# A transformer tower on one core: how the row of negated maxima reaches the scores

## The chip, the cores and the metric

The kernel runs on one core of a Trainium2 chip. The metric is the device time of one execution in microseconds (us). A core has TensorE (PE in the profile; PEld is its weight load), VectorE (DVE), ScalarE (ACT), GpSimd (POOL), SyncE (SP) and 16 DMA engines. Each engine runs its own instruction stream in order and waits on semaphores.

## The reference

An encoder with 4 heads of 4 layers each over 4 sequences of 512 tokens with 128 features, then one attention and one mixture of 16 experts. 16 (head, layer) pairs times 4 sequences make 64 units, and these take most of the time:

```python
def run_head(hp):
    wq, bq_, wk, bk_, wv, bv_, wo, bo_, g, b = hp
    x = enc_input
    for l in range(L):
        xn = _layernorm(x, g[l], b[l])
        q = xn @ wq[l] + bq_[l]
        k = xn @ wk[l] + bk_[l]
        v = xn @ wv[l] + bv_[l]
        scores = jnp.einsum('bqd,bkd->bqk', q, k) * scale
        scores = jnp.where(mask3 == 0, NEG_INF, scores)
        a = jax.nn.softmax(scores, axis=-1)
        o = jnp.einsum('bqk,bkd->bqd', a, v) @ wo[l] + bo_[l]
        x = x + o
    return x
```

Layer norm's scale and shift and all biases are folded into the weights: `g` holds Wq and Wk in one matrix, `wvo` Wv and Wo, and feature 0 of the normalised input `z` is a one that carries the biases.

## The kernel before

A unit (g, b) is pair g on sequence b, numbered n = 4g + b. The kernel is written by hand: one block of code per engine, each calling its own `step(g, j)` for j = 0 to 3, with waits by count on semaphores. `run_steps` (L261) runs pairs -1 and 0, a loop over pairs 1 to 14, and pair 15. In one step several units are in work at once (`unit(g, j, ahead)`): `now` has its scores and exponentials, `last` the rest of its product with the values, `nxt` its rough scores and maxima, `nxt2` is transposed and projected, `nxt3` and `nxt4` are normalised.

What a unit goes through:

- `project` (L402): T = g x z into the PSUM bank `TB`. The operands are split into a high and a low part (`zh`, `zl`, `g_hi`, `g_lo`), so a product of full precision takes three matmuls. ScalarE writes the high part `th` (L681), VectorE the low part `tl` (L896). There are two buffers of each, by the parity of the sequence.
- `rough_scores` (L374): four products of `th` and `zh` only, 128 queries each, into two banks in turn; queries are in the partitions. VectorE's `maxima` (L841) takes the maximum of each query over its 512 keys, in bf16, into column c of `mcol`. The third rough score waits for the first maximum, the fourth for the second.
- `inject` (L411): the softmax needs each query's maximum subtracted, and in the real scores (L348) the queries lie along the free dimension. Row 0 of `zh` is all ones, so minus the maxima as row 0 of the right operand does it. Four products of a column of `mcol` with the negated identity `negident` add the negated maxima to row 0 of `TB`; ScalarE writes that row of `th` anew (L668); only then VectorE computes `tl`.
- `scores` (L348): for each of the four blocks of 128 keys three matmuls, `zh` x `th` (L356), `zh` x `tl` (L357) and `zl` x `th` (L358); ScalarE writes the exponentials `prob` (L642).
- `times_values` (L360, matmuls L369), over two steps; VectorE adds the result to `X` (L885, `x_updated`).

TensorE's order within a step (L460 to L494): at j = 2 `fold_2` of the next pair's weights; scores(now, 0), times_values(last, 2), rough_scores(nxt, 0), turn_z(nxt2) (four transposes, L390), rough_scores(nxt, 1), times_values(last, 3), rough_scores(nxt, 2 and 3), scores(now, 1), at j = 1 `fold_1` (L427), scores(now, 2), inject(nxt) (L416), values(nxt2) (L398), scores(now, 3), times_values(now, 0 and 1), project(nxt2). A full-precision product of 128 columns shows as two loads and two matmuls, so `values` and one call of `times_values` have eight of each. At j = 1 `values` also waits for `w1_copied`, ScalarE's copy of fold_1's result (L631).

VectorE's order (L862 to L915): at j = 2 `low_weights` (L837, L839), the four maxima of nxt, `X` of last, `zl` of nxt2, `tl` of nxt, `z` of nxt3, statistics of nxt4. SyncE issues the next pair's weight loads (`load_pair`, L298; five DMAs, behind a wait for `w_ready`) and, in pair -1, the copies of `X` for the other heads (L318), each behind a wait for `x_ready`.

## Time and profile before

| | |
|---|---|
| median of 3 runs | 794.79 us (794.66 to 795.33) |
| profiled execution, span | 791.8 us |
| TensorE busy | 97%, weight loads 83% |
| VectorE, ScalarE, GpSimd busy | 76%, 55%, 18% |
| DMA, mean rate | 15 GB/s |
| granted TensorE clock | 1.000 of full speed |

The span runs from the first to the last instruction; 3.0 us of the median lie outside it. The pairs' loop takes from about 40 to 680 us; the attention and the experts follow. Starts of matmuls and weight loads are recorded, ends of matmuls are modelled, so distances between starts say more than busy times. In the timeline a weight load starts while the matmul before it still runs, unless it waits for something.

### The profile page before, as it was taken

What the parts mean: (1) busy time and instruction counts of PE and PEld (TensorE: products, weight loads), DVE (VectorE), ACT (ScalarE), POOL (GpSimd) and SP (SyncE); (2) the same over time, 40 slices, a digit from 0 to 9 for tenths busy, and PEclk for the clock granted to TensorE, in tenths of its full rate; (3) what the DMA queues carried; (4) which work ended last, traced back from release to release, by engine and by line L of the source; (5) the groups of instructions that cost most, each with busy time, mean ns of one, the idle gap of its engine ahead of it and who ended that gap; (6) DMA issues with size and microseconds to landing.
All of it is one profiled execution on the core that took longest, in us unless ns stands there. A gap on an engine that the chain in (4) does not pass through costs nothing.

```text
span 791.8 us, 17078 instructions
## 1 busy us (share of the span) xinstructions
PE 767.9 (97%) x5035; PEld 653.5 (83%) x5035; DVE 601.4 (76%) x2251; ACT 439.4 (55%) x783; POOL 141.6 (18%) x275
## 2 busy tenths in 40 slices
PE   4899999999999999999999999999999999989998
PEld 3688888888888888888888888888888888867886
DVE  7978777777777777777777777777777778886896
ACT  2365555555555555555556555555555555556752
POOL 4132211111111111111111111111111108131000
PEclk9999999999999999999999999999999999999999
DMA  6210000000000000000000000000000000000000
GB/s 195 87 47 14 2 15 0 13 0 13 0 13 0 13 0 13 0 13 0 13 0 13 0 13 0 13 0 10 3 1 13 0 0 1 1 1 1 15 20 20
DMA packets 14694, 11.49 MB, mean 15 GB/s; under 512 B 1648, under 2 KB 12464, under 8 KB 14512
## 3 DMA queue, kind: packets, MB, share of 16 engines
q1 hardware_dynamic: 14432, 10.71, 4.4%
q10 hardware_dynamic: 240, 0.52, 0.2%
q8 instruction: 11, 0.18, 0.1%
q14 instruction: 11, 0.09, 0.0%
HBM read 7.02 MB, written 1.05 MB: 10 GB/s over the span
## 4 chain that ended last, share of the span: by engine, by line
PE 89%; DVE 9%; issue 1%; POOL 1%; ACT 0%; DMA 0%; SPq 0%; DVEq 0%
PE bank L369 27%; PE bank L398 9%; PE bank L382 8%; PE bank L358 7%; PE bank L356 7%; PE bank L357 7%; PE bank L390 3%; PE bank L416 2%; PE bank L583 2%; PE bank L584 2%; PE bank L407 2%; PE bank L409 2%; PE bank L408 2%; PE bank L585 2%; PE bank L427 1%; DVE stats L854 1%
## 5 line engine op out<-in xcount | busy, mean ns | idle before, releaser
L369 PEld LDWEIGHTS bank<-val,prob 128*128 128x128 f32 x2048 | 257.9, 191 | 14.1 <-ACT prob L642 0.3
L848 DVE CUSTOM_DVE_ANT_0 bank<-bank,key_mask 128x512 f32<-128x512 f32 x256 | 173.9, 709 | 119.3 <-PE bank L382 119.0
L369 PE MATMUL bank<-val,prob 128*128 128x129 f32 x2048 | 259.3, 275 | 0.0
L642 ACT ACTIVATE prob<-bank,key_bias 128x512 f32<-128x512 f32 x256 | 175.9, 687 | 103.7 <-PE bank L358 94.6
L382 PE MATMUL bank<-zh,th 128*128 128x512 f32 x256 | 117.0, 487 | 1.5 <-ACT th L681 0.8
L356 PE MATMUL bank<-th,zh 128*128 128x512 f32 x256 | 108.8, 425 | 0.0
L681 ACT ACTIVATE th<-bank,some_key 128x512 fp32r<-128x512 f32 x64 | 44.0, 688 | 111.5 <-PE bank L409 111.5
L358 PE MATMUL bank<-th,zl 128*128 128x512 f32 x256 | 101.0, 395 | 0.0
L357 PE MATMUL bank<-tl,zh 128*128 128x512 f32 x256 | 100.6, 393 | 0.0
L1139 POOL TENSOR_TENSOR veps<-mv,eps_in 128x4 f32<-128x4 f32 x64 | 13.0, 203 | 461.4 <-DVE mv L859 461.4
L398 PE MATMUL bank<-wvo,zT 128*128 128x128 f32 x512 | 76.0, 293 | 1.2 <-ACT zT L660 1.2
L885 DVE SCALAR_TENSOR_TENSOR X<-bank,rsum,X 128x128 f32 (+1 forms) x240 | 67.6, 344 | 9.2 <-DVE rsum L878 5.1
L902 DVE TENSOR_SCALAR z<-X,mv,rstd 128x127 f32 (+1 forms) x256 | 74.2, 354 | 0.0
L398 PEld LDWEIGHTS bank<-wvo,zT 128*128 128x128 f32 x512 | 63.6, 195 | 9.1 <-ACT zT L660 1.6
L659 ACT CAST zh<-bank 128x512 fp32r<-128x512 f32 x64 | 37.6, 587 | 57.8 <-PE bank L390 57.8
L1142 POOL TENSOR_TENSOR rstd<-veps,half 128x4 f32<-128x4 f32 x64 | 65.5, 1023 | 6.1 <-POOL veps L1139 2.2
L382 PEld LDWEIGHTS bank<-zh,th 128*128 128x128 f32 x256 | 49.1, 192 | 15.6 <-DVE mcol L848 12.9
L358 PEld LDWEIGHTS bank<-th,zl 128*128 128x128 f32 x256 | 48.1, 188 | 11.1
L854 DVE BATCH_NORM_STATS2 stats<-X 128x6 f32 (+1 forms) x256 | 55.4, 280 | 0.1
L357 PEld LDWEIGHTS bank<-tl,zh 128*128 128x128 f32 x256 | 48.6, 190 | 7.2
L356 PEld LDWEIGHTS bank<-th,zh 128*128 128x128 f32 x256 | 48.7, 190 | 4.3
L896 DVE SCALAR_TENSOR_TENSOR tl<-bank,some_key,th 128x512 fp32r<-128x512 f32 x64 | 47.8, 746 | 5.7 <-ACT th L668 5.7
(163 smaller groups left out, 1043.0 us busy)
## 6 DMA issues: line engine op xcount, KB each, us to landing
X<-X SPq DMA_DIRECT2D x4, 768.0 KB, 3.8
mask_b<-in_mask_BS_i SPq DMA_DIRECT2D x1, 1024.0 KB, 4.5
w_raw<-in_L_tok_Wq SPq DMA_DIRECT2D x16, 64.0 KB
w_raw<-in_L_tok_Wk SPq DMA_DIRECT2D x16, 64.0 KB
w_raw<-in_L_tok_Wv SPq DMA_DIRECT2D x16, 64.0 KB
w_raw<-in_L_tok_Wo SPq DMA_DIRECT2D x16, 64.0 KB
out_h<-acc_out SPq DMA_DIRECT2D x16, 64.0 KB, 1.5
ids_b<-in_x ACTq DMA_DIRECT2D x1, 256.0 KB, 3.4
```

Source lines behind the costliest of these rows:

```text
L356: pe.matmul(o, zh[b][:, ks], th[b % 2][:, :], start=True, stop=False)
L357: pe.matmul(o, zh[b][:, ks], tl[b % 2][:, :], start=False, stop=False)
L358: pe.matmul(o, zl[b][:, ks], th[b % 2][:, :], start=False, stop=True).then_inc(sc_ready, 1)
L369: mm = pe.matmul(OB[c // 2][:, c % 2, :], prob[kc][:, c * P:(c + 1) * P], val[b][:, kc, :], start=(kc == 0 and c % 2 == 0), stop=(kc == NC ...
L382: pe.matmul(SA[c % 2][:, :], th[b % 2][:, c * P:(c + 1) * P], zh[b][:, :], start=True, stop=True).then_inc(sa_ready, 1)
L398: mm = pe.matmul(XB[:, c * P:(c + 1) * P], zT[b][:, c * P:(c + 1) * P], wvo[:, :], start=True, stop=True)
L642: act.activation(prob[kc][:, :], SC[kc % 2][:, :], ACT.Exp, bias=key_bias[:, b * NC + kc:b * NC + kc + 1]).then_inc(exp_done, 1)
L848: dve.tensor_tensor_reduce(out=sa, in0=sa, in1=key_mask[:, b, :], scale=1.0, scalar=-3e38, op0=ALU.add, op1=ALU.max, accum_out=mcol[:, c:c ...
L854: ins = dve.bn_stats(stats[i][:, c, :], x[:, c * P:(c + 1) * P])
L885: ins = dve.scalar_tensor_tensor(out=xs, in0=OB[c // 2][:, c % 2, 0:P], scalar=rsum[:, c:c + 1], in1=xs, op0=ALU.mult, op1=ALU.add)
L902: ins = dve.tensor_scalar(z[nxt3[1] % 2][:, c, 1:P], X[:, nxt3[0] % H, nxt3[1], c * P + 1:(c + 1) * P], mv[nxt3[1] % 2][:, c, 0:1], rstd[n ...
L1142: pool.tensor_tensor(rstd[i][:, :], veps[i][:, :], half[:, :], ALU.pow).then_inc(rstd_ready, 1)
```

## The change

VectorE now computes the minimum of the negated, masked rough scores and writes it in fp32 to `negmax` (two buffers). SyncE waits for the four columns and issues one DMA that writes the 128 x 4 values as one row of 512 into row 0 of `tl`, 16 bytes for each partition. As query 4q + c then has to lie in partition q, column c, the rough scores take every fourth column of `th` as their stationary operand. Row 0 of `th` stays what ScalarE wrote at first. `tl` is computed at the beginning of VectorE's step, ahead of the maxima, and the first scores of a unit wait for the DMA of their parity (`row_landed`). The four products, ScalarE's activation, `mcol`, `negident` and their semaphores are gone.

```diff
--- before.py
+++ after.py
@@ -108,7 +108,6 @@
 
         K = sb("K", [P, C_END])
         ident = K[:, C_ID:C_ID + P]
-        negident = sb("negident", [P, P], BF16)
         tri = sb("tri", [P, P], BF16)
         ones = sb("ones", [P, P], BF16)
         rows = sb("rows", [ROW_END, P])
@@ -158,7 +157,7 @@
         th = [sb(f"th{i}", [P, S], F32R) for i in range(2)]
         tl = [sb(f"tl{i}", [P, S], F32R) for i in range(2)]
         val = [sb(f"val{i}", [P, NC, P + 1]) for i in range(4)]
-        mcol = sb("mcol", [P, NC], BF16)
+        negmax = [sb(f"negmax{i}", [P, NC]) for i in range(2)]
         prob = [sb(f"prob{i}", [P, S]) for i in range(NC)]
         rsum = sb("rsum", [P, NC])
 
@@ -212,8 +211,8 @@
             sem, "stats_ready mv_ready veps_ready rstd_ready z_ready".split())
         zt_ready, zt_copied, zhi_ready, zlo_ready = map(sem, "zt_ready zt_copied zhi_ready zlo_ready".split())
         v_ready, v_copied, t_ready, th_ready = map(sem, "v_ready v_copied t_ready th_ready".split())
-        sa_ready, max_ready, inj_ready, row_ready, tl_ready = map(
-            sem, "sa_ready max_ready inj_ready row_ready tl_ready".split())
+        sa_ready, max_ready, tl_ready = map(sem, "sa_ready max_ready tl_ready".split())
+        row_landed = [sem("row_landed_even"), sem("row_landed_odd")]
         sc_ready, exp_done, av_done, rsum_ready, x_updated = map(
             sem, "sc_ready exp_done av_done rsum_ready x_updated".split())
 
@@ -316,6 +315,13 @@
 
                     sp.wait_ge(x_ready, j + 1)
                     sp.dma_start(X[:, 1:H, j, :], X[:, 0:1, j, :].to_broadcast([P, H - 1, S])).then_inc(x_copied[j], 16)
+                nxt = unit(g, j, 1)
+                if nxt:
+
+                    t = nxt[1] % 2
+                    at_least(sp, max_ready, NC * (nxt[2] + 1))
+                    sp.dma_start(tl[t][0:1, :].bitcast(F32).rearrange("o (p c) -> o p c", c=NC),
+                                 negmax[t][:, :]).then_inc(row_landed[t], 16)
 
             sp.dma_start(mask_b[:, :], mask.rearrange("b s -> (b s)").unsqueeze(0).to_broadcast([P, B * S])).then_inc(ld_mask, 16)
             load_pair(0)
@@ -351,6 +357,7 @@
                 at_least(pe, exp_done, NC * n + kc - 1)
                 if kc == 0:
                     at_least(pe, tl_ready, n + 1)
+                    at_least(pe, row_landed[b % 2], 16 * (g * (B // 2) + b // 2 + 1))
                 ks = slice(kc * P, (kc + 1) * P)
                 o = SC[kc % 2][:, :]
                 pe.matmul(o, zh[b][:, ks], th[b % 2][:, :], start=True, stop=False)
@@ -379,7 +386,7 @@
                     if isinstance(g, int) and n == 0:
                         pe.wait_ge(x_ready, 2)
                 at_least(pe, max_ready, NC * n + c - 1)
-                pe.matmul(SA[c % 2][:, :], th[b % 2][:, c * P:(c + 1) * P], zh[b][:, :],
+                pe.matmul(SA[c % 2][:, :], th[b % 2][:, :].rearrange("p (q c) -> p c q", c=NC)[:, c, :], zh[b][:, :],
                           start=True, stop=True).then_inc(sa_ready, 1)
 
             def turn_z(u):
@@ -407,15 +414,6 @@
                 pe.matmul(TB[:, :], g_hi[:, :], zh[b][:, :], start=True, stop=False)
                 pe.matmul(TB[:, :], g_hi[:, :], zl[b][:, :], start=False, stop=False)
                 pe.matmul(TB[:, :], g_lo[:, :], zh[b][:, :], start=False, stop=True).then_inc(t_ready, 1)
-
-            def inject(u):
-
-                g, b, n = u
-                at_least(pe, max_ready, NC * (n + 1))
-                for c in range(NC):
-                    mm = pe.matmul(TB[0:1, c * P:(c + 1) * P], mcol[:, c:c + 1], negident[:, :],
-                                   start=False, stop=True, skip_group_check=True)
-                mm.then_inc(inj_ready, 1)
 
             def fold_1(gw, n2):
 
@@ -480,7 +478,6 @@
                     at_least(pe, v_copied, gw * B - 1)
                     fold_1(gw, nxt2)
                 if now: scores(now, 2)
-                if nxt: inject(nxt)
                 if nxt2:
                     if j == 1 and gw is not None:
                         at_least(pe, w1_copied, g + 2)
@@ -662,11 +659,6 @@
                 if j == 1 and gw is not None:
                     copy_fold_1(gw)
                 if now: exps(now, 2)
-                if nxt:
-
-                    at_least(act, inj_ready, nxt[2] + 1)
-                    act.activation(th[nxt[1] % 2][0:1, :], TB[0:1, :], ACT.Identity,
-                                   scale=some_key[0:1, nxt[1]:nxt[1] + 1]).then_inc(row_ready, 1)
                 if last_pair(g) and j == 3:
                     experts_high(2)
                     experts_high(3)
@@ -790,8 +782,7 @@
             dve.wait_ge(ld_times, 32)
             dve.tensor_scalar(mask_rows[:, :], mask_i[:, :], 0, NEG, ALU.is_equal, ALU.mult).then_inc(mask_rows_ready, 1)
             dve.wait_ge(ld_const, 16)
-            dve.tensor_copy(tri[:, :], K[:, C_TRI:C_TRI + P])
-            dve.tensor_scalar(negident[:, :], ident, -1.0, None, ALU.mult).then_inc(setup, 1)
+            dve.tensor_copy(tri[:, :], K[:, C_TRI:C_TRI + P]).then_inc(setup, 1)
 
             def some_keys():
 
@@ -841,12 +832,10 @@
             def maxima(u, c):
 
                 g, b, n = u
-                if c == 0:
-                    apart(dve, inj_ready, n)
                 apart(dve, sa_ready, NC * n + c + 1)
                 sa = SA[c % 2][:, :]
-                dve.tensor_tensor_reduce(out=sa, in0=sa, in1=key_mask[:, b, :], scale=1.0, scalar=-3e38,
-                                         op0=ALU.add, op1=ALU.max, accum_out=mcol[:, c:c + 1]).then_inc(max_ready, 1)
+                dve.tensor_tensor_reduce(out=sa, in0=sa, in1=key_mask[:, b, :], scale=-1.0, scalar=3e38,
+                                         op0=ALU.add, op1=ALU.min, accum_out=negmax[b % 2][:, c:c + 1]).then_inc(max_ready, 1)
 
             def row_stats(x, n, i):
 
@@ -866,6 +855,11 @@
                     low_weights(gw)
                 if isinstance(g, int) and (g, j) == (-1, 3):
                     dve.wait_ge(mask_ready, 1)
+                if nxt:
+                    at_least(dve, th_ready, nxt[2] + 1)
+                    t = nxt[1] % 2
+                    dve.scalar_tensor_tensor(out=tl[t][:, :], in0=TB[:, :], scalar=some_key[:, nxt[1]:nxt[1] + 1],
+                                             in1=th[t][:, :].bitcast(F32), op0=ALU.mult, op1=ALU.subtract).then_inc(tl_ready, 1)
                 if nxt: maxima(nxt, 0)
                 if nxt: maxima(nxt, 1)
                 if nxt: maxima(nxt, 2)
@@ -890,11 +884,6 @@
                     at_least(dve, zt_copied, nxt2[2] + 1)
                     dve.tensor_tensor(zl[nxt2[1]][:, :], zT[nxt2[1]][:, :], zh[nxt2[1]][:, :].bitcast(F32),
                                       ALU.subtract).then_inc(zlo_ready, 1)
-                if nxt:
-                    at_least(dve, row_ready, nxt[2] + 1)
-                    t = nxt[1] % 2
-                    dve.scalar_tensor_tensor(out=tl[t][:, :], in0=TB[:, :], scalar=some_key[:, nxt[1]:nxt[1] + 1],
-                                             in1=th[t][:, :].bitcast(F32), op0=ALU.mult, op1=ALU.subtract).then_inc(tl_ready, 1)
                 if nxt3:
                     at_least(dve, rstd_ready, nxt3[2] + 1)
                     at_least(dve, zt_ready, nxt3[2] - 1)
```

## Rows read from the trace of the kernel before

**Rows 1.** The page, part 1: busy time, share of the span, instructions, by engine.

```profile
PE 767.9 (97%) x5035; PEld 653.5 (83%) x5035; DVE 601.4 (76%) x2251; ACT 439.4 (55%) x783; POOL 141.6 (18%) x275
```

**Rows 2.** The page, part 4: the chain that ended last, shares of the span.

```profile
PE 89%; DVE 9%; issue 1%; POOL 1%; ACT 0%; DMA 0%; SPq 0%; DVEq 0%
```

**Rows 3.** Groups by line and shape: busy us, mean ns, idle time before, releaser.

```profile
L885 DVE SCALAR_TENSOR_TENSOR X<-bank,rsum,X 128x128 f32 x224 | 63.1, 344 | 9.1 <-DVE rsum L878 5.1
...
L896 DVE SCALAR_TENSOR_TENSOR tl<-bank,some_key,th 128x512 fp32r<-128x512 f32 x64 | 47.8, 746 | 5.7 <-ACT th L668 5.7
...
L668 ACT ACTIVATE th<-bank,some_key 1x512 fp32r<-1x512 f32 x64 | 42.4, 663 | 2.5 <-PE bank L416 2.5
...
L416 PE MATMUL bank<-negident,mcol 128*1 128x128 bf16 x256 | 24.8, 219 | 0.9 <-DVE mcol L848 0.9
```

**Rows 4.** Timeline, an ordinary step: start us, us, engine, line, operation [idle before].

```profile
411.23 0.39 PE L358 MATMUL bank<-th,zl 128*128 128x512 f32 x1
...
411.55 0.20 PEld L416 LDWEIGHTS bank<-negident,mcol 128*1 128x1 bf16 x4 [0.35 <-DVE mcol L848]
...
411.76 1.13 DVE L885 SCALAR_TENSOR_TENSOR X<-bank,rsum,X 128x128 f32 x4 [0.22 <-DVE rsum L878]
...
412.75 0.19 PEld L356 LDWEIGHTS bank<-th,zh 128*128 128x128 f32 x1
...
413.33 1.99 PEld L369 LDWEIGHTS bank<-val,prob 128*128 128x128 f32 x16
...
415.81 0.19 PEld L356 LDWEIGHTS bank<-th,zh 128*128 128x128 f32 x1
```

**Rows 5.** Timeline, the same step's beginning: eight loads without an injection.

```profile
405.85 0.19 PEld L356 LDWEIGHTS bank<-th,zh 128*128 128x128 f32 x1
...
406.54 0.39 PE L358 MATMUL bank<-th,zl 128*128 128x512 f32 x1
406.54 1.09 PEld L369 LDWEIGHTS bank<-val,prob 128*128 128x128 f32 x8
...
407.55 0.19 PEld L382 LDWEIGHTS bank<-zh,th 128*128 128x128 f32 x1
```

**Rows 6.** Timeline, the injection in the step j = 1.

```profile
421.60 0.48 ACT L631 COPY w_til<-bank 128x384 f32<-128x384 f32 x1
...
421.86 0.40 PE L358 MATMUL bank<-th,zl 128*128 128x512 f32 x1
...
422.50 0.97 PEld L398 LDWEIGHTS bank<-wvo,zT 128*128 128x128 f32 x8
```

**Rows 7.** Timeline, TensorE's weight loads of the third and fourth rough score.

```profile
419.31 0.19 PEld L382 LDWEIGHTS bank<-zh,th 128*128 128x128 f32 x1
419.70 0.19 PEld L382 LDWEIGHTS bank<-zh,th 128*128 128x128 f32 x1 [0.19 <-DVE mcol L848]
419.81 0.19 PEld L356 LDWEIGHTS bank<-th,zh 128*128 128x128 f32 x1
```

**Rows 8.** Two lines' instructions: ns min/median/max, first and last start, form.

```profile
L1042 DVE TENSOR_REDUCE group<-gate x4: 220/220/221, 726.5 to 765.0; 128x16 f32<-128x64 f32 x4
...
L1044 DVE TENSOR_REDUCE member<-gate x4: 251/255/258, 726.6 to 765.1; 128x16 f32<-128x64 f32 x4
```

**Rows 9.** Timeline, VectorE ahead of the first maximum in a step j = 2.

```profile
428.13 0.27 DVE L839 TENSOR_TENSOR wvo<-wvo,bo_row 1x128 f32<-1x128 f32 x1
...
429.30 0.70 DVE L848 CUSTOM_DVE_ANT_0 bank<-bank,key_mask 128x512 f32<-128x512 f32 x1 [0.90 <-PE bank L382]
```

**Rows 10.** The page, part 6: DMA issues, KB each, median us to landing.

```profile
X<-X SPq DMA_DIRECT2D x4, 768.0 KB, 3.8
...
out_h<-acc_out SPq DMA_DIRECT2D x16, 64.0 KB, 1.5
```

**Rows 11.** Timeline, the first scores and the fourth copy of X.

```profile
37.88 0.49 PE L356 MATMUL bank<-th,zh 128*128 128x512 f32 x1
...
37.94 0.59 SPq L318 DMA_DIRECT2D X<-X  x1
```

## The prediction

> **What bounds the kernel now.** I read the page first: the shares of the engines, then the chain that ended last. TensorE is busy 97% of the span [rows 1] and holds 89% of the chain [rows 2]. So the time is what TensorE's instruction stream takes, and a change is worth what it takes out of that stream or puts into it as a wait. ScalarE and VectorE matter only where TensorE waits for them. The groups by line then give the price of the removed operations [rows 3], but their busy times can't be used as they stand: ends of matmuls are modelled, and they overlap. What the injection costs is read from starts, in the timeline of the steady loop, as the distance between a matmul ahead of it and the first load behind it. A step (one unit) takes 9.96 us there: the load of L356 that opens it comes at 405.85 and, one step on, at 415.81 [rows 4, 5].
>
> **The injection, gone from TensorE.** In an ordinary step the last matmul of `scores(now, 2)` starts at 411.23 and the first weight load of `scores(now, 3)` at 412.75: 1.52 us [rows 4]. Between them stand the four injecting products and the eight loads of `values`. The same pattern without injection is `scores(now, 0)` followed by `times_values(last, 2)`: also eight loads of 128 columns between a 512-column matmul and the next load, 406.54 to 407.55: 1.01 us [rows 5]. So the injection costs 0.51 us of TensorE's stream, far more than its busy time of 24.8 us / 64 = 0.39 us [rows 3], because the load of L416 can't be drawn ahead: it waits for the last maximum, and `values`' first load waits behind it. `values` follows the injection 62 times in the loop, and 47 of these steps are ordinary: 47 x 0.51 = 24.0 us. (The last injection has no `values` behind it; its 0.4 us are left out.)
>
> In the step j = 1, 15 times, `values` waits for `w1_copied` as well. ScalarE's copy (L631) starts at 421.60 and takes 0.48, so it ends at 422.08; a waiting load starts about 0.1 us behind its releaser, 422.18, against 422.50 now [rows 6]. That leaves 0.32 us, x 15 = 4.8 us.
>
> **What is late next.** `times_values(now, 0)` needs `x_updated`. VectorE's L885 group ends at 411.76 + 1.13 = 412.89, and the first load of the group starts at 413.33 now and would like to start at 412.82 [rows 4]. It starts at 412.99 instead; as such a load is otherwise drawn ahead of a 0.23 us matmul, 0.06 us is lost in a step like this and nothing where L885 is a little earlier. I take 0.03 x 47 = 1.4 us. The other waits behind the gap (`exp_done`, `zlo_ready`) have over 0.5 us left.
>
> **ScalarE and VectorE.** ScalarE loses one activation of 0.66 us per unit [rows 3]; nothing of TensorE waits for ScalarE in that place, so this is worth nothing. VectorE's own sum stays the same: the fused minimum has the same shape as the fused maximum. The 0.75 us of `tl` [rows 3] moves ahead of `maxima`, where VectorE sits idle until the first rough score. This time is shortest in the step j = 2: 0.90 us (the bracket of the row at 429.30) [rows 9]. There VectorE is free at 428.13 + 0.27 = 428.40, `tl` ends at 429.15 and the first maximum starts at 429.30, so it is covered by 0.15 us. Were that cover gone, the maxima would come late and TensorE would wait for the second of them (below) by as much, 15 times. Zero.
>
> **The strided stationary.** The rough scores now take the columns c, c+4, c+8, ... of `th`, 16 bytes apart, as stationary operand. No row shows a strided weight load. The contiguous one occupies the load path 0.11 us (419.70 to 419.81) [rows 7]. From below the extra is 0. From above I take a load twice as long, +0.11. Between the two lies the nearest row: VectorE reduces the same 128x64 tile once contiguously, 220 ns, and once with reads 16 bytes apart, 255 ns [rows 8]: 35 ns over 64 reads, 0.55 ns more for each. If a read pays this addition on TensorE too, a load of 128 grows by 0.07 us. If instead the pace of strided reads is the limit, then it is VectorE's contiguous pace plus 0.55: the same kind of operation takes 746 ns for 512 columns and 344 for 128 [rows 3], 402 / 384 = 1.05 ns a column, so 1.6 ns, 0.20 us for 128 reads and +0.09 for a load. I take 0.08, since this is the only row in which an engine reads SBUF at this distance.
>
> What hangs on +0.08: of the four rough scores of a unit, the first stands in a run of loads of 128 columns and pays it in full. The second and third pay it too, but the fourth waits for the second maximum now, and its load, which could have started with the third's matmul at 419.42, starts at 419.70 [rows 7]; the L356 load behind it could have come at 419.65 and comes at 419.81. So 0.16 us of wait absorbs the second's and third's 2 x 0.08. The fourth's load stands behind the wait, uncovered, and pays. Two payments a unit: 2 x 0.08 x 63 = 10.1 us (bounds 0 and 2 x 0.11 x 63 = 13.9 us).
>
> A rule of the Trainium skill speaks against the change here ("Advanced Engine Details and Errata", section "SBUF Cachelines"): SBUF has lines of 16 bytes, at least two accesses have to fall on a line to hide its latency, and an access pattern that takes a new line each time is penalised. By that rule rival A below is out and the time lies at or above the forecast; without it A stands as well. The 255 ns row agrees for VectorE; no run so far shows it for TensorE.
>
> **The DMA.** One per unit: 128 pieces of 16 bytes, 2 KB, issued by SyncE. The maxima are ready when the load of L416 now starts, 411.55, and the scores that read the row load at 415.81, which becomes 415.30 [rows 4]: 3.7 us of cover. Landing times in the trace: 64 KB to memory 1.5 us, 768 KB from SBUF to SBUF 3.8 us [rows 10]. I take 2.0 us, near the smaller one, and 0.1 us for the wait to be seen, so the DMA costs nothing in the loop; if it took all of 3.8 it would cost 0.1 us a unit. On SyncE the wait for the maxima stands ahead of the next five weight loads. `load_pair` waits for `w_ready`, which VectorE counts up at j = 2, so they are issued there now; they would go out behind the DMA of j = 3, over one step later. They are needed by `fold_1` at j = 1 of the next pair, over a step behind that: some 10 us of cover for 5 issues and 256 KB. Nothing.
>
> **The start.** Here the queue does cost. For unit 0 SyncE's DMA stands behind the fourth copy of `X`, which waits for `x_ready`. That copy is issued at 37.94, just behind the first scores at 37.88 [rows 11]; by the lighter VectorE order it may go out 1 us earlier, and the row is issued 0.6 us behind it, into rings filled with 768 KB that take 3.8 us [rows 10]. The row lands near 41, so the first scores wait some 3 us longer than now, and TensorE, idle till then, runs the next products at the slow pace of the start (its 512-column matmuls are modelled at 0.6 us there against 0.4 in the loop). Once, 4 us (2 to 6).
>
> **The sum**, against the profiled execution: 791.8 - 24.0 - 4.8 + 1.4 + 10.1 + 4.0 = 778.5 us. The median of the runs shown is 794.79, 3.0 above this span; so 781.5 us.
>
> **The rivals.**
> A. The strided load costs nothing: TensorE may fetch weights in a way that VectorE's read says nothing about. Then 778.5 - 10.1 + 3.0 = 771.4 us. For it: the load path and VectorE's read are different ports. Against: the one row with this distance.
> B. The strided load is far longer. The extra e is paid once by the first, and by the rest as the larger of e and 3e - 0.28 (two payments, plus what of the fourth's load exceeds the 0.12 us left under the third's matmul, less 0.16 of absorbed wait). Without stride cost the gain is 23.4 us, 0.37 a unit; 4e - 0.28 = 0.37 gives e = 0.16. So from a load of 0.27 us, 2.5 times today's, the change is slower than before; at four times (e = 0.33) it costs 1.04 a unit, 66 us, and the time is 837 us. Against it: the VectorE row is 1.2 times, not 4.
> C. The row lands too late. By the cover above (3.7 us) and a gain left of 13.3 us / 63 = 0.21 a unit, a latency of over 3.9 us from maximum to usable row ends slower than before: at 4.5 us it is 0.8 x 63 = 50 us of wait, 832 us. For it: each piece is its own 16-byte transfer into one partition, and the SBUF-to-SBUF row has 3.8. Against it: that one moved 768 KB.
> D. The gain doesn't turn up, because a wait that I judged covered takes its place (`x_updated`, or the maxima behind `tl`): 785 to 794 us.
>
> **How the numbers follow.** The forecast, a gain with a strided load that costs +0.05 to +0.13 us, holds 0.48; A 0.33; B 0.05; C 0.07; D 0.07. Its own spread is 777 to 787 us by the bounds of load and start. The range has to take in A, with its start cost: 769 to 787 us. Below 769 and above 787 lie 0.2. This kernel's time can be told from no change at about 0.2%, 1.6 us. Faster 0.87 (the forecast, A, most of D), same 0.03, slower 0.10 (B, C).
>
> **What would show it.** L382's weight loads: near 190 ns as now if A holds, 270 ns if the forecast does, and the distance from the load of the fourth rough score to that of L356 0.11 or 0.19 us. The distance from the last matmul of `scores(now, 2)` to the load of `scores(now, 3)`: 1.0 us in ordinary steps, 1.2 at j = 1. The waits: none of TensorE for the DMA in the loop, one of about 3 us at the start; if C holds, L356 or L357 wait for `tl` by the DMA some 63 times. VectorE's idle time ahead of the first maximum in step j = 2: under 0.2 us where it was 0.90. By the sum an ordinary step takes 9.96 - 0.51 + 0.03 + 0.16 = 9.64 us. The prediction is wrong if it is still over 9.9 us, or if the row's landing time is over 3.7 us.

## The result, and the profile after

The changed kernel takes 791.65 us (median of 5 runs, 791.38 to 792.36), the kernel before 794.79 in as many (794.66 to 795.33): 0.9964 times as long, 95% interval 0.9953 to 0.9975. So it is faster, by more than the 0.2% that can be told apart, but by 3.1 us where 13.3 were forecast.

The page of the profiled execution after (parts 1, 4 and 6), against [rows 1, 2, 10]:

```profile
span 790.6 us, 16499 instructions
...
PE 760.7 (96%) x4775; PEld 672.1 (85%) x4779; DVE 608.5 (77%) x2250; ACT 403.5 (51%) x719; POOL 141.6 (18%) x275
...
PE 89%; DVE 8%; DMA 1%; issue 1%; POOL 1%; ACT 0%; SPq 0%; DVEq 0%
...
tl<-negmax SPq DMA_DIRECT2D x64, 2.0 KB, 1.9
```

TensorE has 256 weight loads fewer, and yet its loads are busy for 18.6 us more. ScalarE lost 35.9 us and VectorE rose by 7.1; TensorE still holds 89% of the chain. The row lands in 1.9 us, inside the 3.7 us of cover. Groups by line and shape after (busy us, mean ns, idle time before and what ended it), then the row of the same operation before, which was not among those that the prediction rests on:

```profile
L389 PEld LDWEIGHTS bank<-zh,th 128*128 128x128 f32 x256 | 78.9, 310 | 8.3 <-DVE negmax L837 2.6 <-ACT th L673 1.6
```

```profile
L382 PEld LDWEIGHTS bank<-zh,th 128*128 128x128 f32 x256 | 49.1, 192 | 15.6 <-DVE mcol L848 12.9 <-ACT th L681 2.0
```

The strided weight load takes 310 ns against 192: +0.12 us, where +0.08 was forecast. The wait for the maximum ahead of it shrank from 12.9 to 2.6 us over the whole run, so part of the longer loads was absorbed. The waits of TensorE after (us in total, times, longest us) show what else is new:

```profile
PEld bank L363 <- issue: 5.0, 1, 5.0
...
PEld bank L405 <- ACT w_til L628: 4.6, 15, 0.3
PE bank L363 <- DMA tl<-negmax: 4.3, 1, 4.3
```

One wait for the row, at the start, none in the loop. An ordinary step of the timeline after, to lay beside [rows 4, 5] (L363, L364 and L365 are `scores`, L389 a rough score, L376 `times_values`, L405 `values`, L837 a maximum, L879 the update of `X`):

```profile
407.30 0.19 PEld L363 LDWEIGHTS bank<-th,zh 128*128 128x128 f32 x1
...
409.01 0.31 PEld L389 LDWEIGHTS bank<-zh,th 128*128 128x128 f32 x1
...
409.81 0.31 PEld L389 LDWEIGHTS bank<-zh,th 128*128 128x128 f32 x1
...
410.02 1.11 PEld L376 LDWEIGHTS bank<-val,prob 128*128 128x128 f32 x8
...
410.62 0.70 DVE L837 CUSTOM_DVE_ANT_0 bank<-bank,key_mask 128x512 f32<-128x512 f32 x1
...
411.05 0.69 PEld L389 LDWEIGHTS bank<-zh,th 128*128 128x128 f32 x2
...
411.64 0.21 PEld L363 LDWEIGHTS bank<-th,zh 128*128 128x128 f32 x1
...
413.04 0.39 PE L365 MATMUL bank<-th,zl 128*128 128x512 f32 x1
...
413.58 1.13 DVE L879 SCALAR_TENSOR_TENSOR X<-bank,rsum,X 128x128 f32 x4 [0.22 <-DVE rsum L872]
...
414.05 0.19 PEld L363 LDWEIGHTS bank<-th,zh 128*128 128x128 f32 x1
...
414.82 1.86 PEld L376 LDWEIGHTS bank<-val,prob 128*128 128x128 f32 x16 [0.24 <-issue]
...
417.18 0.19 PEld L363 LDWEIGHTS bank<-th,zh 128*128 128x128 f32 x1
```

From 413.04 to 414.05 it is 1.01 us where it was 1.52: the injection's 0.51 is gained whole. But the step, 407.30 to 417.18, still takes 9.88 us, against 9.96 before and 9.64 forecast. What was gained behind `scores(now, 2)` is spent between 409.01 and 411.64.

The start, after (compare [rows 11], first scores at 37.88; L416 closes the first `project`):

```profile
29.48 0.63 PE L416 MATMUL bank<-zh,g_lo 128*128 128x512 f32 x1
...
38.37 0.59 SPq L317 DMA_DIRECT2D X<-X  x1
...
39.01 0.63 SPq L323 DMA_DIRECT2D tl<-negmax  x1
...
42.75 0.77 PE L363 MATMUL bank<-th,zh 128*128 128x512 f32 x1 [4.33 <-DMA tl<-negmax]
...
43.31 0.63 PE L364 MATMUL bank<-tl,zh 128*128 128x512 f32 x1
```

The same matmul of the first `project` in the kernel before:

```profile
28.14 0.63 PE L409 MATMUL bank<-zh,g_lo 128*128 128x512 f32 x1
```

The last maximum is there at 36.2, the row is issued at 39.01 behind the copy of `X`, and the scores start at 42.75, 4.9 us later than before. Of this 1.3 us were there already at the first `project` (29.48 against 28.14): TensorE's wait for the mask's DMA at the very beginning was 5.0 us instead of 3.7. Counted from that matmul the scores come 13.3 us later in the changed kernel and 9.7 before, 3.5 us more. The chain of work in that stretch (start, us, what), and two stretches in the view by windows (length; busy us of PE, PEld, DVE, ACT, POOL, each with its instructions; granted clock; DMA share, GB/s):

```profile
38.37 0.59 SPq L317
...
39.01 3.61 DMA tl<-negmax
```

```profile
38.00:42.00 4.00, 0.42 (x1) 0.00 (x0) 2.23 (x10) 0.69 (x1) 1.93 (x5) 1.00 0.59 210
42.00:50.00 8.00, 6.67 (x27) 5.49 (x28) 4.65 (x15) 4.52 (x7) 0.29 (x2) 0.79 0.11 29
```

TensorE works for 0.42 of 4 us, and then the mean granted clock is 0.79 for the next 8, part of them at 1.2 GHz; the second matmul of the scores, 512 columns, is modelled at 0.63 us there, such a one at 0.39 in the loop.

### The profile page after: what moved, and what is told of

It reads as the page before. It is cut to its first block, busy times and chain, and to the rows that moved or that the text cites. A ratio compares the mean times of both kernels' runs of the same rounds, so it can differ in the third digit from the quotient of the medians.

```text
span 790.6 us, 16499 instructions
## 1 busy us (share of the span) xinstructions
PE 760.7 (96%) x4775; PEld 672.1 (85%) x4779; DVE 608.5 (77%) x2250; ACT 403.5 (51%) x719; POOL 141.6 (18%) x275
## 4 chain that ended last, share of the span: by engine, by line
PE 89%; DVE 8%; DMA 1%; issue 1%; POOL 1%; ACT 0%; SPq 0%; DVEq 0%
PE bank L376 28%; PE bank L389 11%; PE bank L363 7%; PE bank L365 7%; PE bank L364 7%; PE bank L405 7%; PE bank L397 4%; PE bank L580 2%; PE bank L581 2%; PE bank L582 2%; PE bank L414 2%; PE bank L415 2%; PE bank L416 2%; PE bank L425 1%; DVE stats L843 1%; DVE z L891 1%
## 5 line engine op out<-in xcount | busy, mean ns | idle before, releaser
L376 PEld LDWEIGHTS bank<-val,prob 128*128 128x128 f32 x2048 | 255.9, 192 | 18.3 <-issue 6.2
L376 PE MATMUL bank<-val,prob 128*128 128x129 f32 x2048 | 260.3, 275 | 0.2 <-DVE h L879 0.2
L837 DVE CUSTOM_DVE_ANT_0 bank<-bank,key_mask 128x512 f32<-128x512 f32 x256 | 175.7, 707 | 70.2 <-PE bank L389 68.2
L389 PE MATMUL bank<-zh,th 128*128 128x512 f32 x256 | 139.2, 585 | 2.3 <-DVE negmax L837 1.5
L363 PE MATMUL bank<-th,zh 128*128 128x512 f32 x256 | 109.0, 426 | 4.4 <-DMA tl<-negmax 4.3
L365 PE MATMUL bank<-th,zl 128*128 128x512 f32 x256 | 101.1, 395 | 0.0
L364 PE MATMUL bank<-tl,zh 128*128 128x512 f32 x256 | 100.9, 394 | 0.0
L389 PEld LDWEIGHTS bank<-zh,th 128*128 128x128 f32 x256 | 78.9, 310 | 8.3 <-DVE negmax L837 2.6
L405 PEld LDWEIGHTS bank<-wvo,zT 128*128 128x128 f32 x512 | 67.4, 195 | 10.2 <-ACT w_til L628 4.6
L879 DVE SCALAR_TENSOR_TENSOR X<-bank,rsum,X 128x128 f32 (+1 forms) x240 | 67.6, 345 | 9.1 <-DVE rsum L872 3.0
L405 PE MATMUL bank<-wvo,zT 128*128 128x128 f32 x512 | 70.9, 282 | 1.2 <-ACT zT L657 1.2
L363 PEld LDWEIGHTS bank<-th,zh 128*128 128x128 f32 x256 | 49.8, 194 | 9.7 <-issue 5.0
L365 PEld LDWEIGHTS bank<-th,zl 128*128 128x128 f32 x256 | 48.2, 188 | 11.1
L364 PEld LDWEIGHTS bank<-tl,zh 128*128 128x128 f32 x256 | 48.6, 190 | 7.0
```

Source lines behind the costliest of these rows:

```text
L363: pe.matmul(o, zh[b][:, ks], th[b % 2][:, :], start=True, stop=False)
L364: pe.matmul(o, zh[b][:, ks], tl[b % 2][:, :], start=False, stop=False)
L365: pe.matmul(o, zl[b][:, ks], th[b % 2][:, :], start=False, stop=True).then_inc(sc_ready, 1)
L376: mm = pe.matmul(OB[c // 2][:, c % 2, :], prob[kc][:, c * P:(c + 1) * P], val[b][:, kc, :], start=(kc == 0 and c % 2 == 0), stop=(kc == NC ...
L389: pe.matmul(SA[c % 2][:, :], th[b % 2][:, :].rearrange("p (q c) -> p c q", c=NC)[:, c, :], zh[b][:, :], start=True, stop=True).then_inc(sa ...
L405: mm = pe.matmul(XB[:, c * P:(c + 1) * P], zT[b][:, c * P:(c + 1) * P], wvo[:, :], start=True, stop=True)
```

## The experiments

Two theories stood at first. By one the strided load has given the gain back, with +0.12 us each and more than two payments a unit, and the start costs the rest. By the other the row's way (the wait on the queue, the pieces of 16 bytes, VectorE's new order) costs in the loop, and the longer load is not what sets the time. Each median below stands beside runs of the kernel before on the same chip (794.37 to 794.82). Diffs are against the changed kernel, the second against the kernel before.

**The contiguous stationary, nothing else changed.**

```diff
-                pe.matmul(SA[c % 2][:, :], th[b % 2][:, :].rearrange("p (q c) -> p c q", c=NC)[:, c, :], zh[b][:, :],
+                pe.matmul(SA[c % 2][:, :], th[b % 2][:, c * P:(c + 1) * P], zh[b][:, :],
```

> The changed kernel with one part undone: the rough scores load 128 adjacent columns of th again instead of every fourth. Row, DMA and order stay. (The maxima then land in the row at other queries of the same unit than their own; a query's softmax takes any constant, so the work is the same.) Theory S, the strided load: the load of L389 takes 310 ns in the changed kernel against 192 before, and the extra 0.12 us is paid three times a step: by the first rough score, by the second (the second maximum waits for it, and the fourth rough score for that maximum) and by the fourth. Then an ordinary step falls from 9.88 to about 9.5 us and the time from 791.7 by 62 x 0.35 = 22 us to 770 us (767 to 773). Theory V, VectorE's new order or the DMA eats the gain: the load is a symptom only, the step stays at 9.8 to 9.9 us and the time at 789 to 792 us.

Measured: 769.66 us (769.50 to 769.82), 0.9687 of before (0.9671 to 0.9704). The stride costs 791.65 - 769.66 = 22.0 us, 0.35 a unit. The second theory is out: the DMA, its pieces and the new order are all still there. The timeline, same piece of a step:

```profile
395.52 0.19 PEld L389 LDWEIGHTS bank<-zh,th 128*128 128x128 f32 x1
...
396.19 0.19 PEld L389 LDWEIGHTS bank<-zh,th 128*128 128x128 f32 x1
...
396.30 1.10 PEld L376 LDWEIGHTS bank<-val,prob 128*128 128x128 f32 x8
...
396.88 0.70 DVE L837 CUSTOM_DVE_ANT_0 bank<-bank,key_mask 128x512 f32<-128x512 f32 x1
...
397.31 0.19 PEld L389 LDWEIGHTS bank<-zh,th 128*128 128x128 f32 x1
...
397.69 0.19 PEld L389 LDWEIGHTS bank<-zh,th 128*128 128x128 f32 x1 [0.19 <-DVE negmax L837]
397.80 0.19 PEld L363 LDWEIGHTS bank<-th,zh 128*128 128x128 f32 x1
398.00 0.70 DVE L837 CUSTOM_DVE_ANT_0 bank<-bank,key_mask 128x512 f32<-128x512 f32 x1 [0.36 <-PE bank L389]
...
399.72 1.13 DVE L879 SCALAR_TENSOR_TENSOR X<-bank,rsum,X 128x128 f32 x4 [0.22 <-DVE rsum L872]
...
400.96 1.86 PEld L376 LDWEIGHTS bank<-val,prob 128*128 128x128 f32 x16 [0.22 <-issue]
```

| us from one load to the next | contiguous | strided |
|---|---|---|
| first rough score to second | 0.67 | 0.80 |
| second to `times_values` | 0.11 | 0.21 |
| `times_values` to third | 1.01 | 1.03 |
| third to `scores(now, 1)`, over the fourth | 0.49 | 0.59 |
| sum | 2.28 | 2.63 |

The first and the second load are paid in full; the third and the fourth together pay once. That makes three payments.

**The stride alone, in the kernel before.** Injection, ScalarE's activation and VectorE's order as they were.

```diff
-                pe.matmul(SA[c % 2][:, :], th[b % 2][:, c * P:(c + 1) * P], zh[b][:, :],
+                pe.matmul(SA[c % 2][:, :], th[b % 2][:, :].rearrange("p (q c) -> p c q", c=NC)[:, c, :], zh[b][:, :],
```

> The kernel before with one part of the change alone: the rough scores take every fourth column of th as stationary operand. Injection, ScalarE's row and the order of tl stay as they were. (The maxima are again those of other queries of the unit.) Theory S: the same 0.35 us a step as in the changed kernel, 794.8 + 22 = 817 us (812 to 820), with weight loads of 310 ns. If the two payments behind the first were absorbed by the wait of the fourth rough score, as forecast, it would be 0.24 a step or 15 us: 810 us. Theory V: 795 to 797 us.

Measured: 816.69 us, 1.0279 (1.0262 to 1.0296), +22.2 us, with the same load as in the changed kernel:

```profile
L382 PEld LDWEIGHTS bank<-zh,th 128*128 128x128 f32 x256 | 78.8, 310 | 7.9 <-DVE mcol L848 1.9 <-ACT th L681 1.8
```

22.2 added here, 22.0 taken away there: the cost doesn't depend on the rest of the change.

**How far apart is too far?** Every second column, 8 bytes apart:

```diff
-                pe.matmul(SA[c % 2][:, :], th[b % 2][:, :].rearrange("p (q c) -> p c q", c=NC)[:, c, :], zh[b][:, :],
+                pe.matmul(SA[c % 2][:, :], th[b % 2][:, :].rearrange("p (h q i) -> p h i q", h=2, i=2)[:, c // 2, c % 2, :], zh[b][:, :],
```

> The changed kernel with the rough scores' stationary operand at every second column of th instead of every fourth: 8 bytes apart, so that two reads fall into 16 bytes. (The maxima land in the row at other queries of the unit; a query's softmax takes any constant.) Theory L, a read costs more only where each takes new 16 bytes: loads of 192 ns and the 770 us of adjacent columns. Theory G, any gap between the columns slows the load: about half of the extra, 250 ns a load and near 780 us, or all of it, 310 ns and 791 us.

Measured: 770.72 us, 0.9696 (0.9680 to 0.9712), 1.1 above the contiguous one, with intervals that overlap. Its load:

```profile
L389 PEld LDWEIGHTS bank<-zh,th 128*128 128x128 f32 x256 | 51.2, 200 | 15.2 <-DVE negmax L837 13.3 <-ACT th L673 1.6
```

200 ns at 8 bytes, 310 at 16: nearly all of the extra comes with the step from 8 to 16 bytes, and not from striding as such. Wider distances were not run. This is the rule of the Trainium skill that the prediction set against the change ("Advanced Engine Details and Errata", "SBUF Cachelines": lines of 16 bytes, and two accesses on a line needed to hide its latency), and here the runs agree with it.

**Which of the four pays?** Only one load strided, `c == 1` or `c == 2`:

```diff
-                pe.matmul(SA[c % 2][:, :], th[b % 2][:, :].rearrange("p (q c) -> p c q", c=NC)[:, c, :], zh[b][:, :],
+                far = th[b % 2][:, :].rearrange("p (q c) -> p c q", c=NC)[:, c, :]
+                near = th[b % 2][:, c * P:(c + 1) * P]
+                pe.matmul(SA[c % 2][:, :], far if c == 1 else near, zh[b][:, :],
```

> The changed kernel with adjacent columns for all rough scores but the second, which keeps every fourth column. The prediction had the second's payment absorbed by the wait of the fourth rough score: 770 us, as with none strided. The new reading of the traces: the second maximum starts when the second rough score ends, and the fourth rough score waits for that maximum, so the second pays 0.12 us less the little that the first maximum leaves (0.05): 0.07 to 0.12 a step, 774 to 777 us.

> The changed kernel with adjacent columns for all rough scores but the third. By both readings its 0.12 us is absorbed, since the fourth waits 0.16 us longer for the second maximum anyway: 770 us (769 to 771). If instead each strided load is paid in full wherever it stands, 0.12 x 62 = 7.4 us: 777 us.

Measured: 777.02 us with the second strided (0.9775, 0.9759 to 0.9791), 7.3 above none; 774.67 with the third (0.9747, 0.9731 to 0.9764), 5.0 above none. The second pays in full, as the table said. The first and the fourth were not strided alone; for them the table stands. How long the fourth rough score's load waits for the second maximum shows in the rows of all its loads, with none strided, with the second and with the third (us in total at the end of each):

```profile
L389 PEld LDWEIGHTS bank<-zh,th 128*128 128x128 f32 x256 | 49.5, 193 | 15.5 <-DVE negmax L837 13.6
...
L391 PEld LDWEIGHTS bank<-zh,th 128*128 128x128 f32 x256 | 56.9, 222 | 15.4 <-DVE negmax L839 13.4
...
L391 PEld LDWEIGHTS bank<-zh,th 128*128 128x128 f32 x256 | 56.6, 222 | 8.6 <-DVE negmax L839 2.7
```

The second's load leaves this wait as it was, 13.4 us against 13.6, so the wait absorbs nothing of it; the third's takes it down to 2.7. Yet the third's time neither reading had: 770 was expected of both. In its timeline (lines below L389 are two further down) TensorE's loads are where they were, and yet something else is late:

```profile
399.83 0.19 PEld L391 LDWEIGHTS bank<-zh,th 128*128 128x128 f32 x1
...
402.11 0.19 PEld L363 LDWEIGHTS bank<-th,zh 128*128 128x128 f32 x1
...
402.43 0.70 DVE L839 CUSTOM_DVE_ANT_0 bank<-bank,key_mask 128x512 f32<-128x512 f32 x1 [0.48 <-PE bank L391]
...
404.14 1.12 DVE L881 SCALAR_TENSOR_TENSOR X<-bank,rsum,X 128x128 f32 x4 [0.21 <-DVE rsum L874]
...
405.38 0.74 PEld L376 LDWEIGHTS bank<-val,prob 128*128 128x128 f32 x6 [0.35 <-issue]
```

From 399.83 to 402.11 it is 2.28 us, as in the contiguous kernel. The third maximum starts 2.60 us after the first rough score's load, against 2.48 there (398.00 - 395.52), and the update of `X` 4.31 against 4.20, and with it `times_values(now, 0)`, which waits for `x_updated`: 5.55 against 5.44. So the third's 0.12 us goes round by VectorE and comes back in TensorE's `times_values(now, 0)`. VectorE's route has three of the four loads on it, the first, second and third, and TensorE's own has three, the first, second and fourth. In the changed kernel, with all four strided, both come later by the same: the update of `X` starts 4.57 us after the first rough score's load instead of 4.20, and `scores(now, 1)` 2.63 us after it instead of 2.28.

**That route, cut.** The third and fourth maxima behind the update of `X` on VectorE, once with no stride, once with the third strided:

```diff
                 if nxt: maxima(nxt, 1)
-                if nxt: maxima(nxt, 2)
-                if nxt: maxima(nxt, 3)
...
+                if nxt: maxima(nxt, 2)
+                if nxt: maxima(nxt, 3)
```

> The run with adjacent columns (769.7 us), with one thing moved on VectorE: the update of X stands between the second and the third maximum instead of behind the fourth. In the ordinary steps of that run the first load of times_values(now, 0) still waits for x_updated and its matmuls start 0.07 us late. Theory X, the chain third maximum, fourth maximum, X, times_values sets these steps: the wait goes, 0.07 x 47 = 3 us, 766 to 767 us. The row is then issued about 1.1 us later, and 1.9 us of landing still fit into the cover. Rival D, the later row makes the first scores wait: each 0.1 us of it costs 6 us, 770 us and up.

> The run in which only the third rough score is strided (774.7 us, 5 us over none), with the same move of X ahead of the third maximum. Its trace shows the third maximum 0.12 us later, X as well, and times_values(now, 0) waiting 0.11 us longer. Theory X: with X ahead of the third maximum this path is gone, and the time is that of adjacent columns with X early, 766 to 767 us. If the 5 us are TensorE's own (a longer load in its stream), they stay: 771 to 772 us.

Measured: 767.44 us (767.37 to 768.32; 0.9661, 0.9645 to 0.9677) and 768.59 (767.99 to 770.05; 0.9673, 0.9657 to 0.9689). By the medians the third's load costs 1.1 us with the route cut, which these intervals can't tell from nothing, and 5.0 with it. With no stride the order is worth 769.66 - 767.44 = 2.2 us, less than the 3 expected. The step lengths (distance from one matmul of `g_lo` to the next, read off the timelines of the seven kernels at the same four units) put all this in one table; the means over the 14 steps of each kind in the loop lie within 0.02 of it:

| us a step | before | after | no stride | second alone | third alone | no stride, X early | third, X early |
|---|---|---|---|---|---|---|---|
| j = 0 | 9.96 | 9.88 | 9.50 | 9.64 | 9.60 | 9.43 | 9.46 |
| j = 1 | 10.64 | 10.61 | 10.27 | 10.38 | 10.26 | 10.26 | 10.27 |
| j = 2 | 10.42 | 10.26 | 9.88 | 10.01 | 10.00 | 9.88 | 9.88 |
| j = 3 | 9.96 | 9.81 | 9.44 | 9.57 | 9.54 | 9.43 | 9.43 |

The second pays 0.11 to 0.14 in every step. The third pays 0.10 to 0.12 in all but j = 1, where `values` waits for `w1_copied` and hides it, and with the route cut 0.03 in one step of four. Over the 56 steps of the loop the third adds 551.7 - 547.2 = 4.5 us with the route and 546.5 - 546.0 = 0.5 without. Most of the rest of the 1.1 lies at the start of the profiled executions, in the step that waits for the first row, 15.6 us against 14.7: the second group of scores there has matmuls modelled at 0.63 us in one and 0.40 in the other. That is the clock's pace; whether it fell so by chance or through the load isn't shown.

**The start.** SyncE's row for unit 0 moved ahead of the copy of `X` in the same step, the strided load kept:

```diff
-                if isinstance(g, int) and g == -1:
-
-                    sp.wait_ge(x_ready, j + 1)
-                    sp.dma_start(X[:, 1:H, j, :], ...
                 nxt = unit(g, j, 1)
                 if nxt:
...
+                if isinstance(g, int) and g == -1:
+
+                    sp.wait_ge(x_ready, j + 1)
+                    sp.dma_start(X[:, 1:H, j, :], ...
```

> The changed kernel, with SyncE's DMA of unit 0's row ahead of the fourth copy of X in its queue. In the changed kernel the first scores start at 42.7 us against 37.9 before, behind 4.3 us of waiting for the row's DMA, and the next products run slowly. Theory Q, the queue at the start costs what is seen there: the row lands by 38.3 us, the first scores start near 38.5 us and the time falls by 4 to 6 us, to 786 to 788 us. The rival, that the DMA at the start would be late anyway (its first use): 790 to 792 us.

Measured: 785.94 us, 0.9891 (0.9875 to 0.9908), 5.7 below the changed kernel. The timeline of its start:

```profile
36.23 0.52 SPq L319 DMA_DIRECT2D tl<-negmax  x1
...
38.28 0.76 PE L363 MATMUL bank<-th,zh 128*128 128x512 f32 x1
...
38.39 0.61 SPq L324 DMA_DIRECT2D X<-X  x1
```

The scores start 4.5 us earlier. Over 42 to 50 us the granted clock is 1.00 instead of 0.79, and the first rough score behind these scores is modelled at 0.41 us instead of 0.63. That the other 1.2 us are the clock's wasn't tried by itself.

**Without the stride, each maximum at its own query.** The contiguous stationary needs each column of maxima in its own quarter of the row, so four DMAs of 4-byte pieces, each behind its own maximum:

```diff
-                    at_least(sp, max_ready, NC * (nxt[2] + 1))
-                    sp.dma_start(tl[t][0:1, :].bitcast(F32).rearrange("o (p c) -> o p c", c=NC),
-                                 negmax[t][:, :]).then_inc(row_landed[t], 16)
+                    for c in range(NC):
+                        at_least(sp, max_ready, NC * nxt[2] + c + 1)
+                        sp.dma_start(tl[t][0:1, c * P:(c + 1) * P].bitcast(F32).unsqueeze(2),
+                                     negmax[t][:, c:c + 1].unsqueeze(2)).then_inc(row_landed[t], 16)
```

> The changed kernel with adjacent columns as stationary operand and the right query under each maximum: a row then needs 4-byte pieces, so each of the four columns of maxima goes out as its own DMA of 128 pieces as soon as it is there. Theory S: as with adjacent columns and the one DMA, near 770 us, as the last of the four DMAs is issued 0.5 us later at most and lands in 2 us with 3.7 us of cover. Rival D, pieces of 4 bytes or four DMAs in a row are slow to land (over 3.7 us from the last maximum): the first scores of every unit wait, 0.5 us of lateness more gives 31 us, 800 us and up.

> Both cures together, with the right query under each maximum: four DMAs of one column each, adjacent columns as stationary operand, and SyncE's DMAs for unit 0 ahead of the fourth copy of X. If the two costs are separate they add up: 771.2 less the 5.7 us that the order at the start gave, 765 to 766 us. If the four DMAs need more time at the start than the one (four issues of about 0.5 us each), 767 to 770 us.

> Both cures (763.95 us: four DMAs of one column each, adjacent columns, unit 0's row ahead of the copy of X) and X ahead of the third maximum. By theory X 3 us less, 761 us. By rival D 764 us and up: here the last two DMAs are issued in a row behind the late maxima, so the row lands later than with one DMA.

Measured: 771.22 us with the four DMAs (0.9704, 0.9688 to 0.9720); 763.95 with the row first as well (0.9614, 0.9598 to 0.9630); 762.28 with VectorE's order too (762.26 to 762.63; 0.9598, 0.9582 to 0.9614). The four DMAs cost 1.6 us over the one, where the wait for the row at the start is 5.9 us in place of 4.3. With the row first nothing is left of that: 769.66 - 5.7 = 764.0 is what the one DMA would give. The two costs add up, 763.95 + 22.0 + 5.7 = 791.65, the changed kernel's time. The last kernel is 4.0% faster than the one before, 0.9598 x its time, and part 1 of its page reads

```profile
span 760.5 us, 16863 instructions
...
PE 735.8 (97%) x4779; PEld 644.5 (85%) x4779; DVE 602.4 (79%) x2250; ACT 403.1 (53%) x719; POOL 141.7 (19%) x275
```

The span is 30.1 us shorter than the changed kernel's, and TensorE is as full as ever, 97%: what went was load time and waiting, and the engine is still the bound.

## Why the prediction was wrong in size

Of the steps of the sum these held:

- The injection: 0.51 us forecast, 0.51 found (413.04 to 414.05).
- The step j = 1: forecast 0.32. With no stride the step is 10.64 - 10.27 = 0.37 us shorter, and the wait for `w_til` stands in the waits as foreseen (4.6 us in 15).
- `x_updated`: 1.4 us forecast, spread thin over 47 steps. It is the j = 0 step that waits, 9.50 - 9.43 = 0.07 us, x 16 = 1.1; by the medians of the two kernels 2.2. The size held, but not the spread.
- The DMA: 1.9 us to land where 2.0 was taken, and no wait in the loop, and nothing was lost behind SyncE's new wait.
- `tl` ahead of the maxima in the step j = 2: the wait before the first maximum is 0.34 us where it was 0.90 [rows 9], so the cover held. It is larger than the forecast's 0.15; with no stride it is 0.23, and the strided load makes the first rough score 0.11 later.

What failed is one term of the sum, that of the strided load: 10.1 us forecast, 22.0 measured. Both its factors were too small.

- Its size. "If a read pays this addition on TensorE too" was the choice, from VectorE's 220 and 255 ns [rows 8], and gave +0.08; the load takes +0.12 (310 - 192; between starts +0.10 to +0.13 in the table), about the +0.11 that had been set as the upper bound. VectorE's row had the right sign and the wrong size. At +0.12 with the two payments of the forecast the term is 2 x 0.12 x 63 = 15.1 us, so this is 5.0 of the 11.9 missing.
- Its payments. "So 0.16 us of wait absorbs the second's and third's" was the step that failed, worth the other 6.9. That wait is the fourth rough score's, for the second maximum, and the second maximum starts when the second rough score ends (with no stride at 396.88, 0.69 us behind that score's load; with the stride at 410.62, 0.81 behind it). A later second rough score makes the maximum later by as much: the wait moves along and absorbs nothing of it. Only the third, which lies between, is absorbed. 0.12 x 3 x 63 = 22.7 us, against 22.0. And by the two routes above the third's absorption holds only while the fourth is strided as well: alone, the third comes back through VectorE and costs 5.0 us.

The start was sized at 4 us, with bounds of 2 and 6, against the kernel before, and its mechanism held. Counted from the last matmul of the first `project`, the copy went out 0.9 us earlier (38.37 - 29.48 against 37.94 - 28.14), as allowed for, the row took 3.6 us to land, and the scores came 3.5 us later, not 3. Up to the third `project` that makes 23.1 us in place of 18.9, 4.2 more. The 5.7 us are against another kernel, the changed one with the row first; its scores come 1.0 us earlier than before the change (38.28 - 29.51 against 9.74), and that gain was not in the sum.

The range was also narrower than its own terms. Its top, 787 us, goes with +0.11 for the load; the chance of the forecast was given for up to +0.13, by which two payments and the start's 6 us make 781.5 - 10.1 + 16.4 + 2 = 789.8. The measured 791.65 lies above that too.

The balance. With both costs taken away the kernel takes 763.95 us, 30.9 below the 794.82 of before, where the forecast's other terms give 24.0 + 4.8 - 1.4 = 27.4: 3.5 us too little. From the first to the last `project` the two traces differ by 644.4 - 614.5 = 29.9 us, 2.5 more than 27.4. By the table the 47 ordinary steps gain 0.46, 0.54 and 0.52 us without the stride, 0.51 on the mean and not 0.48, 1.2 us in all; the steps j = 1 give 0.05 x 15 = 0.8; the rest, 0.5, lies in the first and last pairs, where the step ahead of the first scores alone is 1.0 us shorter. Outside of this stretch 0.3 is lost, as the spans differ by 791.8 - 762.2 = 29.6, and 1.3 lies between span and median: the profiled execution of before was a short one, 791.8 us, while in a later run of it 794.83 us go with a span of 792.6.

Of the rivals, A (no cost) is out by the 310 ns, though its 771.4 us is close to what the kernel takes once the stride is gone. D came nearest in time, and not for its reason: no covered wait took the gain. B named the cause and put the point at which nothing is gained at a load 0.16 us longer. But it counted by the same absorption: at e = 0.12 its e and the larger of e and 3e - 0.28 are 0.24 us a unit, and 0.35 was measured. Counted with three payments, and with the gain of the kernel without stride, (794.46 - 769.66) / 63 = 0.39 a unit, the point is 0.39 / 3 = 0.13 us. The load stands at 0.12, and that is why so little is left. C is out by the 1.9 us and by the waits.

## What to carry to other kernels

Look at the stationary operand of every matmul for a distance of 16 bytes between columns before DMAs are saved by it: on the engine that sets the time, four strided loads a unit cost 22.0 us in all, where four small DMAs off its path cost 1.6 more than one. Before a wait is credited with absorbing a delay, follow what releases it back to its own start: if that start lies behind the delay, the wait moves along. And where a transfer joins a queue, look at the place where the queue is full apart from the loop; here that was the start, 5.7 us, with none in the loop.

## What the runs showed that was not expected

- A weight load of 128 columns takes 192 ns contiguous, 200 at 8 bytes' distance and 310 at 16; on the path the contiguous one occupies 0.11 us, the one at 16 bytes 0.21. VectorE's read of 64 columns grows by 35 ns at the same distance [rows 8], TensorE's load of 128 by 118, 1.7 times as much per column.
- An SBUF-to-SBUF transfer of a column into a row lands in 1.9 us, whether in 128 pieces of 16 bytes or of 4 (also 1.9), against 3.8 for 768 KB [rows 10]; behind such a copy it took 3.6.
- A delay of 0.12 us on TensorE that its own loads hid came back over VectorE 3 us later as 0.11.
